# A fused 256-channel block on one NeuronCore: three regions of the program reordered at once (stacking product and last V chunk, last triple's mask and statistics work, last output store)

### What is the reference?

```python
x = x + L0(gn(x))          # frequency-masked attention-like block
x = x + conv3x3(gn(x))     # 256 -> 256 channels, padding 1

def L0(fuse):
    FQ, FK = high_pass(fuse), low_pass(fuse)      # 2-D FFT of quantised |fuse|, 5% cut-off
    q = conv1x1(FQ, Wq, bq)                       # 256 -> 256
    ...
    mask_KQ = softmax(q^T k * scale, axis=0)      # over a batch axis of length 1: all ones
    mask = max(mask_KQ) @ max(q.reshape(B*H, C*W), axis=0)
    v = conv1x1(fuse, Wv, bv)
    return v + v * mask
```

### What was edited?

Stacking: of the last V chunk, half 0, one of two products is issued ahead of the stacking product and the other behind it, ahead of the first fields; half 1 follows the first fields. The two halves get PSUM banks 5 and 7. ScalarE copies half 0 before its first squares and half 1 after the first root. The first query waits for half 0 alone.

Last triple: VectorE applies the last triple's mask before it counts the statistics of two residuals that arrive by transfer; GpSimd issues the last of those transfers ahead of two weight splits; two small statistics fields are written by ScalarE, while VectorE goes on to the last triple's statistics.

Store: of the last chunk, each half's rows 0 to 2 of every four are sent once position 4 is added, and row 3 once position 5 is added: four transfers in all, two of 576 KB and two of 192 KB (rows of 384 bytes).

```diff
--- before.py
+++ after.py
@@ -249,6 +249,8 @@
         sums_x = fb("sums_x", [P, 3, len(ACT_LOADS)])
         mv = fb("mv", [P, HALVES, 2])
         gn_t = fb("gn_t", [P, 8, HALVES])
+        early = stats[:, :, RCH - MEMBERS - 1, 3:6]
+        early_n = float((RCH - MEMBERS) * RC)
         first_bias = fb("first_bias", [P, HALVES])
         pre = fb("pre", [P, 2, TR, HALVES * W])
         ext = fb("ext", [P, 2, LOADS])
@@ -273,6 +275,7 @@
         v_mean_ps = psum[:, 7, 64:64 + HALVES]
         sums_ps = psum[:, 6]
         small_ps = psum[:, 7]
+        v_last_ps = [psum[:, 5], psum[:, 7]]
 
         field_ps = psum[:, 0:4, 0:RC].rearrange("p (f a) n -> p f a n", f=2)
         query_ps = psum[:, 4:4 + RT, 0:C]
@@ -313,6 +316,7 @@
         s_wscaled, s_wexact, s_whi, s_wlo = (sem(n) for n in (
             "weight_scaled", "weight_exact", "weight_hi", "weight_lo"))
         s_zero, s_halo, s_xc = sem("zeros_ready"), sem("halo_ready"), sem("chunk_rows_ready")
+        s_agg, s_early = sem("first_chunks_aggregated"), sem("first_chunks_tuple")
         s_pre, s_pre_scaled = sem("first_rows_summed"), sem("first_rows_scaled")
         s_bias6, s_first_hi, s_first_v, s_first_lo = (sem(n) for n in (
             "first_bias", "first_hi_half", "first_v_half", "first_lo_half"))
@@ -375,11 +379,23 @@
                 sp.wait_ge(s_query, 3 * (MEMBERS * (TRIPLES - 1) + j + 1))
                 sp.dma_start(x_last[:, j], x.rearrange("(a p) n -> p a n", p=P)[:, :, member(TRIPLES - 1, j)]
                              ).then_inc(s_xlast[j], 16)
-            with sp.Fori(0, CCH) as i:
+            with sp.Fori(0, CCH - 1) as i:
                 sp.wait_ge(s_y, YS * i + YS)
                 sp.dma_start(out.rearrange("(a p) n -> p a n", p=P)[:, :, bass.ds(i * CW, CW)],
                              value[:, :, bass.ds(i * CW, CW)]).then_inc(s_stored, 16)
-            sp.wait_ge(s_stored, 16 * CCH)
+
+            def last_rows(m, lo, hi):
+                def of(t):
+                    return t[:, (CCH - 1) * CW:].rearrange("p (t n) -> p t n", t=TR)[:, :, lo * W:hi * W]
+                sp.dma_start(of(out[m * P:(m + 1) * P]), of(value[:, m])).then_inc(s_stored, 16)
+
+            for m in range(HALVES):
+                sp.wait_ge(s_y, YS * CCH - 3 + m)
+                last_rows(m, 0, WT - 1)
+            for m in range(HALVES):
+                sp.wait_ge(s_y, YS * CCH - 1 + m)
+                last_rows(m, WT - 1, WT)
+            sp.wait_ge(s_stored, 16 * (CCH - 1 + 2 * HALVES))
 
 
         @block.gpsimd
@@ -460,9 +476,12 @@
                     if tables:
                         pool.wait_ge(s_field, 3 * i + j + 1)
                         table(i + 1, j)
+                    final = i == TRIPLES - 1 and j == MEMBERS - 1
+                    if before and final:
+                        residual(i - 1, j)
                     if units:
                         weights((MEMBERS * i + j) // WSTEPS, (MEMBERS * i + j) % WSTEPS)
-                    if before:
+                    if before and not final:
                         residual(i - 1, j)
                     if i == TRIPLES - 1 and j < 2:
                         first_rows(j, (2, 0)[j])
@@ -566,6 +585,7 @@
                     v_copy_in_loop(VCOPIES[g])
             for h in range(len(VCOPIES), VHALVES):
                 v_copy_in_loop(h)
+            v_copy(CHUNKS - 1, 0, v_last_ps[0])
 
 
 
@@ -619,11 +639,10 @@
                         spread(i - 1, j - 1)
                     elif before and past(i - 1):
                         spread(i - 2, MEMBERS - 1)
-                    if isinstance(i, int) and i == 0 and j == 0:
-                        v_copy(CHUNKS - 1, 0, v_ps[:, 0])
-                        v_copy(CHUNKS - 1, 1, v_ps[:, 1])
                     if query:
                         root(i, j)
+                    if i == 0 and j == 0:
+                        v_copy(CHUNKS - 1, 1, v_last_ps[1])
                     if query:
                         weights_hi((MEMBERS * i + j) // WSTEPS, (MEMBERS * i + j) % WSTEPS)
 
@@ -637,6 +656,9 @@
                 spread(TRIPLES - 1, j, last_rep[j], last=True)
             act.wait_ge(s_pre, 2)
             act.activation(pre[:, 1], pre[:, 1], ACT.Copy, scale=-4.0).then_inc(s_pre_scaled, 1)
+            act.wait_ge(s_agg, 1)
+            act.activation(early[:, :, 1], mv[:, :, 0], ACT.Copy).then_inc(s_early, 1)
+            act.activation(early[:, :, 2], mv[:, :, 1], ACT.Copy, scale=early_n).then_inc(s_early, 1)
             std(3, 0, 2)
             act.wait_ge(s_zero, 3)
             act.wait_ge(s_pre, 3)
@@ -805,6 +827,12 @@
             sums(CHUNKS - 2, 0)
             sums(CHUNKS - 1, 1, stop=True)
 
+            def last_v_term(m, k):
+                return pe.matmul(v_last_ps[m], wv_sb[:, k, m * P:(m + 1) * P],
+                                 xn[:, k, (CHUNKS - 1) * CHUNK:CHUNKS * CHUNK], start=k == 0, stop=k == HALVES - 1)
+
+            pe.wait_ge(s_vout, 2 * (CHUNKS - 1))
+            last_v_term(0, 0)
             pe.wait_ge(s_ssb, 1)
             pe.matmul(small_ps[0:SK, 0:C], stacker, sums_sb[0:SK, :], start=True, stop=True).then_inc(s_stack_ps, 1)
 
@@ -847,19 +875,20 @@
                     elif not last:
                         fields(i + 1, 0)
                     if isinstance(i, int) and i == 0 and j == 0:
-                        pe.wait_ge(s_vout, 2 * CHUNKS)
+                        pe.wait_ge(s_vout, 2 * CHUNKS - 1)
                     query(i, j)
                     if before:
                         mask_transposes(i - 1, j)
 
+            last_v_term(0, 1).then_inc(s_v, 1)
             pe.wait_ge(s_stack, 1)
-            pe.wait_ge(s_vout, 2 * (CHUNKS - 1))
             fields(0, 0)
-            v_half(CHUNKS - 1, 0)
-            v_half(CHUNKS - 1, 1)
+            last_v_term(1, 0)
+            last_v_term(1, 1).then_inc(s_v, 1)
             pe.wait_ge(s_wq, 16)
             pe.wait_ge(s_bq, 8)
             triple(0, before=False)
+            pe.wait_ge(s_vout, 2 * CHUNKS)
             triple(1)
             with pe.Fori(2, TRIPLES - 1) as i:
                 triple(i)
@@ -1122,21 +1151,21 @@
             with dve.Fori(2, TRIPLES - 1) as i:
                 triple(i)
             triple(TRIPLES - 1, last=True)
-            x1_stats(TRIPLES - 2, 1)
             for j in range(MEMBERS):
                 gain(TRIPLES - 1, j, last_mask_ps[j])
+            x1_stats(TRIPLES - 2, 1)
             x1_stats(TRIPLES - 2, 2)
 
             dve.wait_ge(s_stat2, 2 * (RCH - MEMBERS))
             for a in range(HALVES):
                 ins = dve.bn_aggr(mv[:, a, :], stats[:, a, 0:RCH - MEMBERS].rearrange("p c s -> p (c s)"))
-            step(ins)
-            early = stats[:, :, RCH - MEMBERS - 1, 3:6]
-            mark(dve.memset(early[:, :, 0], float((RCH - MEMBERS) * RC)))
-            mark(dve.tensor_copy(early[:, :, 1], mv[:, :, 0]))
-            step(dve.tensor_scalar(early[:, :, 2], mv[:, :, 1], float((RCH - MEMBERS) * RC), None, ALU.mult))
+            ins.then_inc(s_agg, 1)
+            dve.wait_ge(s_agg, 1)
+            mark(dve.memset(early[:, :, 0], early_n))
             for j in range(MEMBERS):
                 x1_stats(TRIPLES - 1, j, last=True)
+            dve.wait_ge(s_early, 2)
+            dve.wait_ge(dve_step, steps[0])
             dve.wait_ge(s_stat2, 2 * RCH)
             group_norm(1, 2, 0, 2, 2 * MEMBERS + 1, 2 * (RCH - MEMBERS) - 1)
```

### What does the profiler show before the change?

How to read it: one execution, slowest core, us unless ns; L and a number is a source line. 1 busy time by engine, 2 the same in 40 slices (tenths; PEclk the granted TensorE clock), 3 DMA queues, 4 the chain that set the end, 5 groups by cost and what they waited for, 6 DMA issues and landing times.

```text
span 479.0 us, 6477 instructions
## 1 busy us (share of the span) xinstructions
PE 428.0 (89%) x2222; PEld 365.7 (76%) x2222; DVE 374.2 (78%) x615; ACT 217.8 (45%) x304; POOL 115.0 (24%) x148
## 2 busy tenths in 40 slices
PE   0399999998999999992299999999999999999994
PEld 0154444765778777771299999999999999999994
DVE  5879997962579999997799967876894895886750
ACT  1446768945789888872225115115212401511200
POOL 1216200003388898898200000000000000000000
PEclk9999999998999999997589999999999999999999
DMA  8960300224268887886000030030012003003003
GB/s 333 414 248 0 75 1 0 67 67 115 51 116 172 157 154 155 171 179 106 1 1 0 1 131 2 2 131 0 0 45 87 0 0 131 0 0 131 0 0 131
DMA packets 14439, 40.44 MB, mean 84 GB/s; under 512 B 1363, under 2 KB 8150, under 8 KB 14294
## 3 DMA queue, kind: packets, MB, share of 16 engines
q0 software_dynamic: 8400, 15.34, 16.8%
q1 hardware_dynamic: 6022, 24.89, 13.4%
HBM read 30.79 MB, written 9.44 MB: 84 GB/s over the span
## 4 chain that ended last, share of the span: by engine, by line
PE 70%; DVE 8%; ACT 7%; DMA 6%; issue 3%; POOL 3%; SPq 1%; DVEq 1%; ACTq 0%; POOLq 0%
PE psum L902 47%; PE psum L758 10%; DMA xn<-x 3%; DMA table_ring<-inverse 2%; DVE scratch L1065 2%; PE psum L735 2%; PE psum L875 2%; ACT scratch L584 2%; PE psum L723 2%; PE psum L743 2%; PE psum L829 1%; DMA value<-x 1%; ACT scratch L578 1%; ACT psum L575 1%; DVE stats L1099 1%
## 5 line engine op out<-in xcount | busy, mean ns | idle before, releaser
L902 PE MATMUL psum<-v_ring,u_w 128*128 128x384 f32 x1260 | 226.5, 342 | 0.0
L902 PEld LDWEIGHTS psum<-v_ring,u_w 128*128 128x128 f32 x1260 | 226.3, 188 | 0.0
L674 ACT ACTIVATE v_ring<-v_buf 128x768 fp32r<-128x768 f32 x35 | 29.6, 846 | 102.6 <-PE psum L902 94.9
L829 PE MATMUL psum<-wq_sb,scratch 128*128 128x256 f32 x288 | 72.8, 383 | 1.3 <-ACT scratch L584 1.3
L829 PEld LDWEIGHTS psum<-wq_sb,scratch 128*128 128x128 f32 x288 | 49.4, 190 | 13.7 <-ACT scratch L584 1.3
L758 PE MATMUL psum<-xn,scratch 128*128 128x512 f32 x104 | 48.4, 626 | 2.1 <-DVE scratch L952 2.1
L1177 DVE TENSOR_TENSOR v_ring<-v_buf,v_ring 128x768 fp32r<-128x768 f32 x35 | 33.5, 956 | 21.2 <-ACT v_ring L674 21.2
L758 PEld LDWEIGHTS psum<-xn,scratch 128*128 128x128 f32 x104 | 20.6, 201 | 27.9 <-issue 25.3
L985 DVE TENSOR_REDUCE ext<-scratch 128x1 f32<-128x1536 f32 x24 | 40.1, 1747 | 0.0
L681 ACT ACTIVATE odd_b<-psum 128x384 f32<-128x384 f32 x24 | 11.8, 492 | 58.9 <-PE psum L902 58.8
L1065 DVE TENSOR_TENSOR scratch<-scratch,psum 128x768 f32<-128x768 f32 x24 | 22.8, 951 | 20.0 <-ACT scratch L578 15.4
(11 more groups left out here) (124 smaller groups left out, 581.8 us busy)
## 6 DMA issues: line engine op xcount, KB each, us to landing
xn<-x SPq DMA_DIRECT2D x12, 768.0 KB, 12.0
out<-value SPq DMA_DIRECT2D x6, 1536.0 KB, 5.2
value<-x POOLq DMA_DIRECT2D x21, 384.0 KB, 5.4
table_ring<-inverse POOLq DMA_DIRECT2D x24, 288.0 KB, 5.4
region_w<-wconv SPq DMA_DIRECT2D x6, 384.0 KB, 3.3
region_w<-forward SPq DMA_DIRECT2D x1, 1728.0 KB, 19.8
scratch<-x SPq DMA_DIRECT2D x3, 384.0 KB, 4.8
scratch<-wvT SPq DMA_DIRECT2D x1, 256.0 KB, 11.4
```

Of the source, the lines that this page charges most:

```text
L674: act.activation(split_part(p, 0), transformed(p), ACT.Copy).then_inc(s_hi, 1)
L829: pe.matmul(query_ps[:, d], fq[:, j, a, d * P:(d + 1) * P], wq_sb[:, a, :], start=a == 0, stop=False)
L902: last = pe.matmul(product(p, m).rearrange("p t w -> p (t w)"), u_w[:, n, p, wl, m * P:(m + 1) * P], v_ring[:, p % VS, vl, :, n // 3, n % ...
```

### How fast was the old version?

| quantity | before |
|---|---|
| median of 3 runs | 478.71 us (478.51 to 480.32) |
| the profiled execution, own time / span | 480.84 us / 479.0 us |
| TensorE busy, of the span | 428.0 us (89%) |
| VectorE / ScalarE / GpSimd busy | 374.2 / 217.8 / 115.0 us |
| one squaring pass, ScalarE, lines 575 and 578, first step | 0.80 / 0.81 us |
| power add, VectorE, line 1065, mean | 0.951 us |
| root, ScalarE, line 584, mean | 0.845 us |
| V copy, ScalarE, line 538, mean | 0.683 us |
| first statistics aggregation of layer 2 (line 1132) | 226.24 to 227.55 us |
| last statistics aggregation begins (line 928) | 232.03 us |
| last VectorE instruction | 472.71 to 473.27 us |

### What was predicted before the run?

The prediction took chains of waits from engine to engine, not a full engine, to set the pace in three places. Savings of 1.9 + 1.6 + 2.8 = 6.3 us gave 472.4 us, range 470.6 to 474.8 us.

### Did it help?

New time over old: 0.9857, so faster.

| | before | after |
|---|---|---|
| median | 478.61 us (4 runs, 478.37 to 480.32) | 472.30 us (4 runs, 471.85 to 472.89) |
| ratio | | 0.9857 (0.9835 to 0.9879) |
| profiled execution, span | 479.0 us | 471.1 us |
| sums' last products begin to second squares (stacking) | 104.93 to 116.19 us: 11.26 | 104.63 to 113.72 us: 9.09 |
| second squares to first mask spread of the last triple | 116.19 to 218.47 us: 102.28 | 113.72 to 215.82 us: 102.10 |

The kernel is 6.3 us faster by the medians. The two traces differ by 7.9 us, because the traced execution of before was one of its longer ones (480.84 us).

A forecast was written before the change was run, and what follows sets the result against it.

The forecast's parts named there:

- 1.9 us at the stacking product: Last V chunk to second squares: ScalarE reaches its next squares at 114.3 us, against 116.19, and the lead carries through.
- 1.6 us at the last triple: Last triple: the first aggregation still ends near 227.5 us; only the copy and its neighbours are saved, 1.6 us.
- 2.8 us at the store: End of kernel: only 192 KB in 384-byte pieces remain to be moved, which saves 2.8 us.
- 1.35 us as fixed: Store: of 5.2 us from last issue to landing, some 1.35 us has no transfer activity; 3.85 us moves 1536 KB.
- the 1.0 us: Store: moving the last 192 KB takes 0.5 us by bytes, perhaps 1.0 us with short pieces.
- VectorE's wait of 2.37 us: Last triple: VectorE stands 2.37 us for a residual while mask products are ready, so GpSimd's adds start late.
- the stalled copy: Last triple: a copy of two numbers lasts 1.45 us, until GpSimd's adds end.
- the adds would begin 1.5 us earlier: Last triple: applying masks first lets GpSimd's adds begin about 1.5 us earlier.
- the second awaited residual: Last triple: this transfer still lands near 225 us, so the first aggregation ends near 227.5 us as before.
- the 114.3 us of the forecast: Stacking: first fields end near 109.5 us, about 0.4 later; squaring, power add, root, copy and scalings lead to squares at 114.3.
- The fear that the stacking lead would be lost: Middle triples: the stacking gain may partly be lost in residual and table transfers; no size given.
- The strongest way to a slower time: Convolution: granted clock falls from 0.99 to 0.96 after shorter idle stretches, costing about 7 us, giving about 481.5; slower: chance 0.03.

### Why the total was right and its terms were not

The prediction was 472.4 us, as a sum of 1.9 us at the stacking product, 1.6 us at the last triple and 2.8 us at the store. The kernel takes 472.3 us. Measured in the traces, the three terms are 0.5 us or 2.2 us (it depends on the execution of the kernel before), 2.4 us and 3.2 us. Two terms were too small by 1.2 us together, and one was too large by 1.4 us for three of the four runs that set the median of before. That these cancelled is luck.

**The main cause.** Over half of the gain is the store. Ahead of the last add the changed kernel has sent all but 192 KB, so the end of the span is 2.52 us behind that add and not 5.73: 3.2 us. With the store part alone that stretch was 2.55 us, and the kernel took 476.65 us against 479.14 (ratio 0.9933, 0.9908 to 0.9957). With the same four transfers all held back to the last add it took 479.57 us (ratio 1.0011), so it is the early bytes and not the split. The rest is mostly the last triple, 2.4 us; its part alone has the ratio 0.9944 (0.9922 to 0.9966).

**The store, predicted 2.8 us.** The mechanism was right, the term too small. 1536 KB take 5.2 us from issue to landing and 192 KB take 2.1 us. The prediction took 1.35 us as fixed and allowed 1.0 us for moving 192 KB in short pieces of 384 bytes: 2.35 us, where 2.1 were measured. The term that was mis-sized is the 1.0 us: the transfer engines were busy for 0.70 us with that piece. The last 0.1 us of the difference lies around the transfer, between the add and the issue and behind the landing. The Trainium skill, "DMA: Bandwidth & Descriptors", section "Anatomy of one DMA — SWDGE (gpsimd) path", fits a transfer issued by GpSimd as about 2.0 us, most of it the confirmation of the last byte, plus its bytes at 436 GB/s. These stores are issued by SyncE; an estimate by that fit is 5.6 us for the large one and 2.45 us for the small one, a little over the 5.2 and 2.1 us of these traces.

**The last triple, predicted 1.6 us.** That masks first would fill VectorE's wait of 2.37 us, and that the stalled copy would go, was right: the statistics that followed the first aggregation 1.6 us late now follow at once. That the adds would begin 1.5 us earlier was too little: measured from the last triple's first mask spread they begin 2.5 us earlier. The step that failed was that the second awaited residual would still land near 225 us, so that the first aggregation would stay where it was. It starts 6.43 us after the last triple's first mask spread, not 7.77 (226.24 less 218.47): 1.3 us earlier. That transfer was not what VectorE waited for before; its own masks ended at 225.28. And the change issues the transfer 1.0 us earlier: 0.82 us ahead of the first spread, not 0.17 us behind it. With the issue alone put back behind the weight splits, the transfer landed 6.4 us after the first spread, which is 224.8 us on the scale of the kernel before. So "near 225" held for the old order of issue and not for the one that the change makes. VectorE then waited 1.04 us for it, the aggregation started at 7.44 us, and the kernel took 473.35 us against 472.30, four runs of each. So about 1.0 us of the 1.3 comes from the earlier issue and 0.3 us from the masks.

With the copy's stall gone as well, the last aggregation starts 10.76 us after the spread, not 13.56: 2.8 us. Against these stand 0.4 us given back: the two group products and what hangs on them take 5.92 us where they took 5.56, and nearly all of it lies between the start of the first group product and the VectorE instruction that reads it (1.06 us, not 0.69). The part alone shows the same, and the cause stayed open.

The stall itself: the small copy on VectorE, 1.45 us for two numbers per partition, ended at 229.04 us, and GpSimd's last add at 229.01. The Trainium skill, "SBUF — State Buffer", section "SBUF: two separate sides", says that VectorE and GpSimd share one pair of ports, needed by some VectorE instructions only, a float32 copy from SBUF to SBUF among them; whichever of the two starts first holds the pair for its whole instruction. The trace agrees: the copy, begun at 227.59 us, ends together with the add that began ahead of it at 227.2, while the statistics and the aggregation on VectorE (1.01 and 1.31 us) ran beside the adds without such a stall. It was not tried with the copy put back alone, so this cause is argued from the traces and not shown by a run.

**The stacking product, predicted 1.9 us.** The mechanism, a chain of first fields, squares, power add, root, copy and scalings, was right. Its sum was not: the first fields' end at 109.5 and 4.6 us of terms make 114.1 us and not the 114.3 us of the forecast. The squares start at 113.72 in a run that is 0.30 us ahead from before this region, so at 114.0 on the scale of the kernel before; the terms took 4.66 us, and the first fields were delayed by 0.28 us and not by 0.4. The step that failed was to take 116.19 us as the place they start from. In the trace of before, the granted clock was 0.50 from 110 to 112 us, so the V chunk's eight passes took 5.29 us. In two other traces of the same code they took 3.60 us at a granted clock of 1.00. From the sums' last products to the second squares it is then 9.57 us, not 11.26, and the change's 9.09 gain only 0.48 us. All three traces with the new order give 9.09. With this part alone the kernel took 478.23 us against 479.14 (ratio 0.9971, 0.9953 to 0.9989), 1.4 us less by the ratio. The times of the kernel before fall into two groups; the median with this part alone is 0.3 us below that of the lower group (478.49) and 2.2 us below that of the upper (480.45).

So part of what it gives is steadiness. TensorE was busy for 0.67 of the 2 us from 106 to 108 us before the clock fell, with gaps of 0.51 and 0.97 us that the unslowed traces of that order have too; in the changed kernel it is busy for 1.99. Of the unchanged kernel's 28 runs 15 lie from 478.2 to 479.2 us and 13 from 480.0 to 481.0 us; the 10 with this part alone lie between 477.6 and 479.1, without an upper group. That the upper group is the half clock rests on four traces, two slowed and two not. The granted clock over the whole execution fits but does not settle it: 0.977 in eight of the 15 shorter runs and at most 0.974 in the 13 longer ones, yet the shorter ones have 0.970 among them as well. Filling the idle time with products that nobody reads points the same way (3.60 us in its one trace, no run above 480.3 us), but these were too long and delayed the chain by 0.78 us. So the idle time as the cause of the half clock is not shown.

**The sum.** 0.48, 2.44 and 3.21 us are 6.1 us, against a measured 6.2 us from 478.51 (the median of the three shorter of the first four runs of before) to 472.30. The traced pair, 7.9 us apart, has the slowed V passes in it (1.69 us).

**The middle triples and the clock.** The fear that the stacking lead would be lost in the residual and table transfers was unfounded: 102.28 us before, 102.10 after, 102.25 with the stacking part alone. The strongest way to a slower time, a lower granted clock through the convolution, did not come: its 1260 products took 226.34 us in each of the two traces, at a granted clock of 1.00. Its price did not add up either: 472.4 us and the 7 us that it was to cost are 479.4 us, level with the kernel before, and not 481.5.

### What carries over to other kernels?

Before a term is read from a stretch of one trace, look at the granted clock there: a chain of products at half clock may be there in only some of the executions, and a change there may then be worth more in spread than in the best time. At the end of a kernel, count the bytes that are left when the last operation ends and send the rest before, spaced out. When a change also moves the issue of a transfer, move its landing in the estimate as well: the next wait is set by that.

### What did the runs show of the hardware?

- The same code with the same idle time ahead of it (0.51 and 0.97 us) was granted the full clock in two traces (eight passes in 3.60 us, 1.00 from 110 to 112 us) and fell to the half clock in two others (5.29 us at 0.50 from 110 to 112 us, and 5.00 us with 0.55 from 108 to 110 and 0.60 from 110 to 112).
- The 36 products at the start of the convolution, which follow 13 to 16 us in which TensorE has only four small passes, took from 8.05 to 9.16 us in eight traces (6.5 us at the 0.180 us that each of the 1260 later ones takes). They begin at a granted clock of 0.50, and the full clock is back some 4.5 us later in the kernel before (0.50 until 242 us, 0.95 from 242 to 244) and 5.5 us later in the changed one. The spread of 1.1 us is found with the last-triple part (8.15 to 9.16) and without it (8.05 to 9.11).
- Four stores issued back to back took up to 1.31 us each to issue, where the same four spaced out took 0.38 to 0.40 us.
- A store of 192 KB in pieces of 384 bytes landed 2.1 us after its issue, one of 1536 KB in 5.2 us: 3.1 us for 1344 KB more (1.376 million bytes), or 444 GB/s. By the busy time of the transfer engines the short pieces moved at 279 GB/s and the large store at 411, so they cost some 0.2 us at this size.
